# Down weights of the last FFN prepared by ScalarE and VectorE instead of GpSimd, and a block of VectorE work placed behind the last expert item

## The chip, the cores and the metric

One Trainium2 chip, all 8 cores, one launch. Each core runs the same program on its own share: core pairs share a batch element, and each core owns 128 of its 256 tokens. The time is the device time of the slowest core in microseconds (us), the median of several executions. Engines are called TensorE (PE in the profile; PEld are its weight loads), VectorE (DVE), ScalarE (ACT), GpSimd (POOL) and SyncE (SP, which here issues most DMAs).

## The reference, cut to what matters

```python
x = x + xattn(layernorm(x), ctx)            # 16 heads, 8 kv heads, 256 tokens
x = x + moe_ffn(layernorm(x))               # 8 experts (176 wide), top 2, and a shared one (352 wide)
x = x + mamba(ctx, z=layernorm(x))          # scan over ctx; y * silu(z), columns of y are the state channels
x = x + fp8_ffn(layernorm(x))               # 256 -> 768 -> 256

def _quantized_matmul(x, w, scale):
    wq = w.astype(jnp.float8_e4m3fn).astype(x.dtype)
    y = jnp.einsum('bsi,io->bso', x, wq)
    return y * scale
def fp8_ffn(x):
    fuse = silu(qmm(x, gate_w, gate_scale)) * qmm(x, up_w, up_scale)
    return qmm(fuse, down_w, down_scale)
```

All in float32. A weight that is too large for the 8-bit format becomes NaN in the cast, so the kernel must find such weights and carry the NaN on.

## The kernel before, in words

The attention runs in 8 rounds of two heads, with the state scan of the third layer on VectorE and GpSimd beside it (up to about 100 us). Then comes the mixture stage, which the change touches. It has ten items, `ITEMS` (line 68): five chunks of 352 hidden columns (the shared expert first, then four pairs of experts) for the OTHER 128 tokens, then the same five for the OWN tokens. OWN tokens are the ones whose result this core writes; OTHER tokens are needed only because the gate of the third layer mixes all tokens of the batch element into the core's rows.

For item m TensorE runs `gate_up(m)` (line 444: 8 matmuls), then `hid_transposes(m - 1)` (line 456: 3) and `down(m - 2)` (line 466: 6). `gate_up(m)` waits for `h_ready` of item m - 2 and the transposes for that of their own item. ScalarE applies the SiLU (`hid_silu`, line 671) and copies the transposed block back (`hid_copy`, line 679). VectorE multiplies SiLU, routing weight and up product (`hidden`, line 933, signalled by `h_ready`). All engines execute in program order, and semaphores tie them together. There is no planner: the order is written out by hand.

VectorE fills the time between items with other work: the rounding of the three 8-bit weight matrices of the last FFN (`rounding`, line 834: six blocks of 768 columns, four steps each; `ROUND_ORDER` starts with blocks 4 and 5, the two halves of the down matrix `raw1[2]`). `ROUND_AT_ITEM` (line 73) says how many steps follow each item's product. At items 0, 1 and 3 there are also the OWN residual, a norm and the routing (`gates(OWN)`, line 903, some 17 small operations that wait twice for GpSimd's exponentials), at item 2 `sum_y` (line 802), at item 7 the residual and statistics of the OTHER tokens (`residual`, line 948), and at item 8 the overflow flag of the gate and up weights (line 855), the norm of the OTHER tokens (128 columns) and `gate_y(OTHER)` (line 956), which multiplies ScalarE's SiLU of that norm (`z_gate`, line 685) by the scan's result.

GpSimd does three things to each half of the down matrix once VectorE has rounded it: `overflow` (line 1024) multiplies it by 7.3e35 and then by 0 into `nan_part` and adds that to the weights, and `scale_down` (line 1034) multiplies the half by the row of column scales. ScalarE then multiplies each 128-row block by its row scale (`scale_rows`, line 689, at items 5 and 6). The exponentials of the OWN tokens' routing stand between the two halves in GpSimd's queue (lines 1084 to 1088).

Behind item 9 VectorE waits for the last down product, takes the OWN residual and its statistics (`keep_residual`, line 943), and the tail follows: norm, inverse root on GpSimd, SiLU on ScalarE, gated product, transposes, another norm, the FFN's 72 bfloat16 matmuls (line 518) and 12 float32 ones with the down matrix (line 535), and the output. `keep_clock` (line 307) puts matmuls without a use into TensorE's waits there. The order that the prediction follows, on ScalarE:

```python
for m in range(len(ITEMS) + 1):
    if m < len(ITEMS):
        hid_silu(m)
...
    if m >= 1:
        hid_copy(m - 1)
    if m in (5, 6):
        scale_rows(m - 5)
    if m == Z_OTHER_AT_ITEM:
        z_gate(OTHER, LN_Z_OTHER)
z_gate(OWN, LN_Z_OWN)
```

Of the kernel before, what the change touches and what calls it, by code (L numbers as in the profile page):

```python
# [10 lines left out]
ALU = mybir.AluOpType  # L11
# [3 lines left out]
P = 128  # L15
CORES = 8
B, T, D = 4, 256, 256
# [54 lines left out]
ROUND_STEPS = [(n, step) for n in ROUND_ORDER for step in range(4)]  # L72
ROUND_AT_ITEM = (0, 2, 3, 1, 4, 4, 4, 4, 2, 0)
assert sum(ROUND_AT_ITEM) == len(ROUND_STEPS)
ROUNDER = 1.5 * 2.0 ** 20
WARM = (4, 4, 1)
WARM_START = 5
Z_OTHER_AT_ITEM = 8


def build_program(nc, x, ctx_t, ctx_seq, wkv, wq, wo, ffn0, ffn1, small, mask, down_scale, bc_rows, out):
    stack = ExitStack()
    with stack:
# [3 lines left out]
        def sem(name):  # L87
            return stack.enter_context(nc.semaphore(name))
# [70 lines left out]
        kt_flat = kt[:, :, :].rearrange("p g t -> p (g t)")  # L159
        nan_part = kt_flat[:, 0:ROUND]  # L160
        hidt = pt[:, :, :, :, :].rearrange("p a s h t -> p (a s h t)")[:, 0:HT * CB * P].rearrange("p (k b t) -> p k b t", k=HT, b=CB)
# [15 lines left out]
        def small_(name):  # L177
# [40 lines left out]

        z_silu, round_step, q1_ready, x_middle, x_low, down_by_row, down_by_column = (
            sem(n) for n in ("z_silu", "round_step", "q1_ready", "x_middle", "x_low", "down_by_row", "down_by_column"))  # L220
        g1_filled, u1_filled, h1_silu, h1_ready, d1_done, out_ready = (
# [56 lines left out]
        def _(pe):  # L278
# [252 lines left out]

            pe.wait_ge(down_by_row, 2)
            for j in range(J1):
# [5 lines left out]
        def _(act):  # L539
# [149 lines left out]
            def scale_rows(half):  # L689
                act.wait_ge(down_by_column, half + 1)  # L690
                for j in range(half * J1 // 2, (half + 1) * J1 // 2):
                    w = raw1[2][:, j * D:(j + 1) * D]
                    last = nc.scalar.activation(w, w, ACT.Identity, scale=small_("u_scale")[:, j:j + 1])
                last.then_inc(down_by_row, 1)

            tokens_copy(OTHER)
# [3 lines that stand above are left out]
                if m == 2:  # L700
                    tokens_copy(OWN)
                if m >= 1:
                    hid_copy(m - 1)
                if m in (5, 6):
                    scale_rows(m - 5)
                if m == Z_OTHER_AT_ITEM:
                    z_gate(OTHER, LN_Z_OTHER)
            z_gate(OWN, LN_Z_OWN)
# [9 lines left out]
        def _(dve):  # L718
# [115 lines left out]
            def rounding(i):  # L834
# [18 lines left out]
                last.then_inc(round_step, 1)  # L853

            def overflow_flag():
                dve.wait_ge(round_step, len(ROUND_STEPS))
                both = largest[:, :, 0:2 * PART1 // ROUND]

                link(v_.tensor_scalar(both[:, 0, :], both[:, 0, :], 256.0 * ROUNDER, None, ALU.subtract))
                link(v_.tensor_tensor(both[:, 0, :], both[:, 0, :], both[:, 1, :], ALU.max))  # L860
                link(v_.reduce_max(nan_flag[:, :], both[:, 0, :], AX.X))
                v_.tensor_scalar(nan_flag[:, :], nan_flag[:, :], 7.3e35, 0.0, ALU.mult, ALU.mult).then_inc(nan_ready, 1)
# [100 lines left out]
            for m in range(len(ITEMS)):  # L963
# [4 lines left out]
                if m == 1:  # L968
                    normalise(LN_MOE_OWN, (OWN,))
                if m == 2:  # L970
                    sum_y()
                if m == 3:
                    gates(OWN)
                for i in range(ROUND_AT_ITEM[m]):
                    rounding(sum(ROUND_AT_ITEM[:m]) + i)
                if m == Z_OTHER_AT_ITEM - 1:
                    residual(OTHER, LN_Z_OTHER)
                if m == Z_OTHER_AT_ITEM:
                    overflow_flag()
                    normalise(LN_Z_OTHER, (OTHER,), P)  # L980
                    gate_y(OTHER)
            residual(OWN, LN_Z_OWN)
# [20 lines left out]
        def _(pool):  # L1003
# [15 lines left out]
            def inverse_root(n, first, last):  # L1019
                pool.wait_ge(mv_ready, n + 1)  # L1020
                r = rstd[:, first:last + 1]
                gp.tensor_tensor(r, r, neg_half[:, first:last + 1], ALU.pow).then_inc(rstd_ready, 1)  # L1022

            def overflow(n):

                k, at = divmod(n * ROUND, PART1)
                w = raw1[k][:, at:at + ROUND]
                pool.wait_ge(round_step, ROUND_STEPS.index((n, 3)) + 1)
                if n != ROUND_ORDER[0]:
                    pool.wait_ge(q1_ready, ROUND_ORDER.index(n))  # L1030
                link(gp.tensor_scalar(nan_part, w, 7.3e35, 0.0, ALU.mult, ALU.mult))
                gp.tensor_tensor(w, nan_part, w, ALU.add).then_inc(q1_ready, 1)

            def scale_down(half):
                if half == 0:
                    pool.wait_ge(dsc_in, 16)
                pool.wait_ge(q1_ready, half + 1)
                w = raw1[2][:, half * PART1 // 2:(half + 1) * PART1 // 2].rearrange("p (j d) -> p j d", d=D)
                gp.tensor_tensor(w, w, dscale[:, :].unsqueeze(1).to_broadcast([P, J1 // 2, D]), ALU.mult).then_inc(down_by_column, 1)

# [42 lines left out]
            add_y(PAIRS - 1)  # L1083
            overflow(ROUND_ORDER[0])
            scale_down(0)
            gate_exponentials(OWN)
            overflow(ROUND_ORDER[1])
            scale_down(1)
            inverse_root(LN_Z_OTHER, OTHER, OTHER)
# [82 lines left out]
```

## Time and profile before

| | |
|---|---|
| median of 3 runs | 162.85 us (162.46 to 162.90) |
| the profiled execution, its own time | 163.41 us |
| its span (slowest core, core 2) | 161.6 us; the eight cores lie between 153.8 and 161.6 |
| TensorE busy | 142.0 us (88%) |
| VectorE busy | 117.1 us (72%) |
| ScalarE busy | 73.5 us (45%) |
| GpSimd busy | 50.2 us (31%) |
| TensorE's mean granted clock | core 2 0.958, core 0 0.989, core 7 0.999 |
| chain that ended last, by engine | DVE 32%, PE 26%, DMA 13%, POOL 10%, issue 10%, ACT 6% |

Busy time says how much an engine worked, not whether it set the end. That is read from the timelines, where a row gives the start, the length, the operation, and in square brackets how long its engine sat idle before it and what ended the wait. The granted clock is a share of 2.4 GHz, so 0.50 is 1.2 GHz. All times below are from the start of the span of core 2, unless another core is named.

### The profile page before, as it was taken

How to read it: one execution, taken by the hardware profiler on the slowest of the kernel's cores; microseconds unless marked ns; L12 is line 12 of the kernel's file. 1: busy time of each engine (PE TensorE's matmuls, PEld its weight loads, DVE VectorE, ACT ScalarE, POOL GpSimd, SP SyncE). 2: the span in 40 equal slices, each digit the busy share in tenths (PEclk: the TensorE clock that was granted, in tenths of full speed). 3: DMA queues.
4: the chain of work that ended last, by engine and by line, in shares of the span. 5: the costliest groups of instructions: out<-in, count | busy, mean ns of one | idle time of the engine just before them, and what ended most of it. 6: DMA issues, size and time to landing. Idle time of an engine off the chain costs nothing.

```text
span 161.6 us, 2014 instructions; the slowest of 8 cores (153.8 to 161.6 us)
## 1 busy us (share of the span) xinstructions
PE 142.0 (88%) x636; PEld 102.4 (63%) x636; DVE 117.1 (72%) x278; ACT 73.5 (45%) x189; POOL 50.2 (31%) x42
## 2 busy tenths in 40 slices
PE   7836899999879999999999969899896899397793
PEld 5515557838566868677665846577574576286592
DVE  0691143899789698999949897999699999705531
ACT  3130256794977696959686302412253220210140
POOL 2100000002814445367369534529547001001100
PEclk9995569999999999999999999999999999969999
DMA  4889300599980099229999000000000000000000
GB/s 147 121 192 418 140 0 17 144 299 340 343 354 9 0 255 403 88 44 111 142 332 412 23 2 0 0 0 4 0 4 0 0 0 0 0 0 2 4 0 32
DMA packets 4653, 17.71 MB, mean 110 GB/s; under 512 B 514, under 2 KB 1698, under 8 KB 3746
## 3 DMA queue, kind: packets, MB, share of 16 engines
q1 hardware_dynamic: 4208, 17.00, 34.5%
q10 hardware_dynamic: 434, 0.57, 1.5%
q8 instruction: 5, 0.08, 0.2%
q14 instruction: 6, 0.05, 0.1%
HBM read 17.42 MB, written 0.16 MB: 109 GB/s over the span
## 4 chain that ended last, share of the span: by engine, by line
DVE 32%; PE 26%; DMA 13%; POOL 10%; issue 10%; ACT 6%; SPq 1%; POOLq 0%; DVEq 0%; ACTq 0%
DMA wq_sb<-in_wq 7%; DMA c_rows<-bc_rows 6%; PE bank L334 6%; PE bank L346 5%; POOL ring L1051 4%; DVE ring L792 4%; DVE prob L939 4%; DVE dtu L780 3%; PE bank L518 3%; PE bank L473 3%; PE bank L380 2%; PE bank L370 2%; DVE xc_th L843 2%; POOL ex L1058 2%; DVE raw_gate L847 2%
## 5 line engine op out<-in xcount | busy, mean ns | idle before, releaser
L1051 POOL TENSOR_TENSOR ring<-dtu,b_rows 128x1024 f32<-128x1024 f32 x8 | 22.9, 2864 | 41.1 <-DVE dtu L786 32.8
L792 DVE TENSOR_TENSOR_SCAN ring<-da,ring 128x1024 f32<-128x1024 f32 x8 | 24.1, 3018 | 3.4 <-POOL ring L1051 3.4
L452 PE MATMUL bank<-w,xnt 128*128 128x352 f32 x80 | 25.2, 460 | 0.0
L600 ACT ACTIVATE prob<-prob,s_min 128x256 f32<-128x256 f32 x32 | 15.9, 497 | 11.6 <-DVE s_min L818 11.6
L334 PE MATMUL bank<-xnt,wq_sb 128*128 128x256 f32 x64 | 17.0, 413 | 3.1 <-DMA wq_sb<-in_wq 3.1
L452 PEld LDWEIGHTS bank<-w,xnt 128*128 128x128 f32 x80 | 15.0, 189 | 7.0
L548 ACT ACTIVATE pt<-bank 128x512 f32<-128x512 f32 (+1 forms) x26 | 13.5, 549 | 12.2 <-PE bank L463 12.2
L346 PE MATMUL bank<-kt,qt 128*128 128x256 f32 x64 | 17.0, 413 | 0.7 <-ACT qt L548 0.7
L334 PEld LDWEIGHTS bank<-xnt,wq_sb 128*128 128x128 f32 x64 | 13.1, 207 | 5.5 <-DMA wq_sb<-in_wq 3.5
L380 PE MATMUL bank<-wo_sb,ot 128*128 128x256 f32 x64 | 15.7, 388 | 0.9 <-ACT ot L548 0.9
L473 PE MATMUL bank<-w,pt 128*128 128x256 f32 (+1 forms) x60 | 16.1, 412 | 0.0
L370 PE MATMUL bank<-pt,vv 128*128 128x512 f32 x32 | 15.2, 598 | 0.5 <-ACT pt L548 0.5
L818 DVE CUSTOM_DVE_ANT_0 prob<-bank,mask_bias 128x256 f32<-128x256 f32 x32 | 12.0, 420 | 4.9 <-PE bank L346 4.7
L346 PEld LDWEIGHTS bank<-kt,qt 128*128 128x128 f32 x64 | 13.1, 208 | 3.3 <-ACT qt L548 1.4
L593 ACT ACTIVATE da<-dtt,acoef 128x255 f32<-128x255 f32 x32 | 14.2, 498 | 2.0 <-DVE dtu L786 2.0
L1022 POOL TENSOR_TENSOR rstd<-rstd,neg_half 128x1 f32<-128x1 f32 (+1 forms) x6 | 3.8, 638 | 33.3 <-DVE rstd L735 33.3
L380 PEld LDWEIGHTS bank<-wo_sb,ot 128*128 128x128 f32 x64 | 11.6, 190 | 4.0 <-ACT ot L548 1.6
L1064 POOL TENSOR_TENSOR ypair<-ypair,ring 128x512 f32<-128x512 f32 x7 | 8.9, 1266 | 13.8 <-DVE ring L799 13.8
L473 PEld LDWEIGHTS bank<-w,pt 128*128 128x128 f32 (+1 forms) x60 | 11.6, 206 | 1.5
L831 DVE TENSOR_SCALAR prob<-prob,s_inv 128x256 f32<-128x256 f32 x32 | 11.0, 406 | 0.3
L677 ACT ACTIVATE prob<-bank 128x352 f32<-128x352 f32 x10 | 4.6, 462 | 14.0 <-PE bank L452 14.0
L360 PEld LDWEIGHTS bank<-sm,prob 128*128 128x128 f32 x64 | 7.3, 141 | 4.8 <-issue 3.2
(140 smaller groups left out, 209.5 us busy)
## 6 DMA issues: line engine op xcount, KB each, us to landing
w<-in_ffn SPq DMA_DIRECT2D x5, 1088.0 KB, 13.4
b_rows<-bc_rows SPq DMA_DIRECT2D x4, 512.0 KB, 6.1
wo_sb<-in_wo SPq DMA_DIRECT2D x1, 2048.0 KB, 14.9
wq_sb<-in_wq SPq DMA_DIRECT2D x1, 1024.0 KB, 13.7
c_rows<-bc_rows SPq DMA_DIRECT2D x4, 256.0 KB, 8.9
wq_sb<-in_wq SPq DMA_DIRECT2D x1, 768.0 KB, 12.8
raw_down<-in_ffn SPq DMA_DIRECT2D x1, 768.0 KB, 16.0
raw_gate<-in_ffn SPq DMA_DIRECT2D x1, 768.0 KB, 16.5
```

Source lines behind the costliest of these rows:

```text
L334: last = mm(bank[2][:, h * T:(h + 1) * T], wq_sb[:, half, d, w], xnt[:, d, :], start=d == 0, stop=d == DB - 1)
L346: last = mm(bank[3 + h][:, tb * T:(tb + 1) * T], qt[:, g % 2, h, tb * P:(tb + 1) * P], kt[:, g, :], start=True, stop=True)
L370: last = mm(bank[7][:, :], vv[:, s, g * P:(g + 1) * P], pt[:, g % 2, s, :, :].rearrange("p h t -> p (h t)"), start=s == 0, stop=s == ST - 1)
L380: last = mm(sums[tb][:, 0:D], ot[:, g, h, tb * P:(tb + 1) * P], wo_sb[:, 2 * g + h, :], start=g == 0 and h == 0, stop=g == G - 1 and h == 1)
L452: last = mm(bank[2 + 2 * n + m % 2][:, 0:CH], xnt[:, d, tb * P:(tb + 1) * P], w0[k][:, at:at + CH], start=d == 0, stop=d == DB - 1)
L473: last = mm(sums[tb][:, 0:D], hidt[0:rows, m % HT, n, :], w0[k][0:rows, DOWN_AT + n * D:DOWN_AT + (n + 1) * D], start=m == ITEMS_OF[tb][0] ...
L548: return nc.scalar.activation(dst, src, ACT.Copy, scale=scale)
L593: nc.scalar.activation(da[:, p % 2, i, e, 1:T], dtt[:, e, 1:T], ACT.Exp, scale=acoef[:, e, v:v + 1]).then_inc(da_ready, 1)
L600: last = nc.scalar.activation(p, p, ACT.Exp, bias=s_min[:, i:i + 1], scale=-1.0, accum_out=s_sum[:, i:i + 1])
L792: v_.tensor_tensor_scan(chained, da[:, p % 2, :, :, :].rearrange("p n e l -> p (n e l)"), chained, 0.0, ALU.mult, ALU.add).then_inc(scanne ...
L818: last = v_.tensor_tensor_reduce(out=prob[:, g % PR, h, tb, :], in0=bank[3 + h][:, tb * T:(tb + 1) * T], in1=mask_bias[:, :], scale=-(floa ...
L1051: gp.tensor_tensor(ring[:, p % 2, :, :, :], dtu[:, :, :].unsqueeze(1).to_broadcast([P, 2, ET, T]), b_rows[:, at:at + 2, :].unsqueeze(2).to ...
```

## The change

GpSimd no longer touches the down weights. The product with 7.3e35 goes to ScalarE, ahead of its row scaling, and each half has a `nan_part` of its own. The product of that with 0, added to the weights, goes to VectorE as `mark_overflow` behind items 4 and 6. The column scaling goes to VectorE too (`scale_columns`), now after the row scaling. `sum_y`, the norm and the gate of the OTHER tokens and the overflow flag move from items 2 and 8 to behind item 9's product, the column scaling behind them. ScalarE's `scale_rows` moves from items 5 and 6 to 3 and 5, and its `z_gate(OTHER)` from item 8 to behind the loop. The roundings are dealt out anew.

```diff
--- before.py
+++ after.py
@@ -70,12 +70,15 @@
 
 ROUND_ORDER = (4, 5, 0, 1, 2, 3)
 ROUND_STEPS = [(n, step) for n in ROUND_ORDER for step in range(4)]
-ROUND_AT_ITEM = (0, 2, 3, 1, 4, 4, 4, 4, 2, 0)
+ROUND_AT_ITEM = (0, 3, 3, 1, 3, 4, 3, 3, 4, 0)
 assert sum(ROUND_AT_ITEM) == len(ROUND_STEPS)
 ROUNDER = 1.5 * 2.0 ** 20
 WARM = (4, 4, 1)
 WARM_START = 5
-Z_OTHER_AT_ITEM = 8
+
+ROWS_AT_ITEM = (3, 5)
+MARKS_AT_ITEM = (4, 6)
+RESIDUAL_AT_ITEM = 7
 
 
 def build_program(nc, x, ctx_t, ctx_seq, wkv, wq, wo, ffn0, ffn1, small, mask, down_scale, bc_rows, out):
@@ -157,7 +160,7 @@
         HID, HT = 4, 2
         hid = prob[:, :, :, :, :].rearrange("p a h t n -> p (a h t n)")[:, 0:HID * CB * P].rearrange("p (k n) -> p k n", k=HID)
         kt_flat = kt[:, :, :].rearrange("p g t -> p (g t)")
-        nan_part = kt_flat[:, 0:ROUND]
+        nan_part = [kt_flat[:, i * ROUND:(i + 1) * ROUND] for i in range(2)]
         hidt = pt[:, :, :, :, :].rearrange("p a s h t -> p (a s h t)")[:, 0:HT * CB * P].rearrange("p (k b t) -> p k b t", k=HT, b=CB)
         qt_flat = qt[:, :, :, :].rearrange("p a h t -> p (a h t)")
         x_left = qt_flat[:, 0:D].rearrange("p (d t) -> p d t", d=DB)
@@ -216,8 +219,8 @@
             sem(n) for n in ("g_filled", "u_filled", "h_silu", "cm_ready", "h_ready", "ht_filled", "ht_ready", "d_done"))
         nan_ready, zeros_ready, silu_loaded = sem("nan_ready"), sem("zeros_ready"), sem("silu_loaded")
 
-        z_silu, round_step, q1_ready, x_middle, x_low, down_by_row, down_by_column = (
-            sem(n) for n in ("z_silu", "round_step", "q1_ready", "x_middle", "x_low", "down_by_row", "down_by_column"))
+        z_silu, round_step, x_middle, x_low, down_by_row, down_ready = (
+            sem(n) for n in ("z_silu", "round_step", "x_middle", "x_low", "down_by_row", "down_ready"))
         g1_filled, u1_filled, h1_silu, h1_ready, d1_done, out_ready = (
             sem(n) for n in ("g1_filled", "u1_filled", "h1_silu", "h1_ready", "d1_done", "out_ready"))
 
@@ -529,7 +532,7 @@
                     for i in range(0 if pair == 2 else 1, 3):
                         hidden_part(pair, n, i)
 
-            pe.wait_ge(down_by_row, 2)
+            pe.wait_ge(down_ready, 2)
             for j in range(J1):
                 pe.wait_ge(h1_ready, j // 2 + 1)
                 last = mm(bank[0][:, 0:D], hid1[:, j, :], raw1[2][:, j * D:(j + 1) * D], start=False, stop=j == J1 - 1)
@@ -687,7 +690,11 @@
                 nc.scalar.activation(yz[:, tb, :], xn[:, tb, 0:P], ACT.Silu).then_inc(z_silu, 1)
 
             def scale_rows(half):
-                act.wait_ge(down_by_column, half + 1)
+
+                n = ROUND_ORDER[half]
+                act.wait_ge(round_step, ROUND_STEPS.index((n, 3)) + 1)
+                w = raw1[2][:, half * PART1 // 2:(half + 1) * PART1 // 2]
+                link(nc.scalar.activation(nan_part[half], w, ACT.Identity, scale=7.3e35))
                 for j in range(half * J1 // 2, (half + 1) * J1 // 2):
                     w = raw1[2][:, j * D:(j + 1) * D]
                     last = nc.scalar.activation(w, w, ACT.Identity, scale=small_("u_scale")[:, j:j + 1])
@@ -701,10 +708,9 @@
                     tokens_copy(OWN)
                 if m >= 1:
                     hid_copy(m - 1)
-                if m in (5, 6):
-                    scale_rows(m - 5)
-                if m == Z_OTHER_AT_ITEM:
-                    z_gate(OTHER, LN_Z_OTHER)
+                if m in ROWS_AT_ITEM:
+                    scale_rows(ROWS_AT_ITEM.index(m))
+            z_gate(OTHER, LN_Z_OTHER)
             z_gate(OWN, LN_Z_OWN)
 
             act.wait_ge(xt_filled, XT_FP8 + 1)
@@ -851,6 +857,18 @@
                     last = v_.tensor_tensor_reduce(out=rounded, in0=expo, in1=w, scale=1.0, scalar=0.0, op0=ALU.subtract, op1=ALU.max,
                                                    accum_out=largest[:, 1, n:n + 1])
                 last.then_inc(round_step, 1)
+
+            def mark_overflow(half):
+
+                dve.wait_ge(down_by_row, half + 1)
+                w = raw1[2][:, half * PART1 // 2:(half + 1) * PART1 // 2]
+                link(v_.scalar_tensor_tensor(w, nan_part[half], 0.0, w, ALU.mult, ALU.add))
+
+            def scale_columns():
+                dve.wait_ge(dsc_in, 16)
+                for half in range(2):
+                    w = raw1[2][:, half * PART1 // 2:(half + 1) * PART1 // 2].rearrange("p (j d) -> p j d", d=D)
+                    v_.tensor_tensor(w, w, dscale[:, :].unsqueeze(1).to_broadcast([P, J1 // 2, D]), ALU.mult).then_inc(down_ready, 1)
 
             def overflow_flag():
                 dve.wait_ge(round_step, len(ROUND_STEPS))
@@ -967,18 +985,19 @@
                     multiply_c(PAIRS - 1)
                 if m == 1:
                     normalise(LN_MOE_OWN, (OWN,))
-                if m == 2:
-                    sum_y()
                 if m == 3:
                     gates(OWN)
                 for i in range(ROUND_AT_ITEM[m]):
                     rounding(sum(ROUND_AT_ITEM[:m]) + i)
-                if m == Z_OTHER_AT_ITEM - 1:
+                if m in MARKS_AT_ITEM:
+                    mark_overflow(MARKS_AT_ITEM.index(m))
+                if m == RESIDUAL_AT_ITEM:
                     residual(OTHER, LN_Z_OTHER)
-                if m == Z_OTHER_AT_ITEM:
-                    overflow_flag()
-                    normalise(LN_Z_OTHER, (OTHER,), P)
-                    gate_y(OTHER)
+            normalise(LN_Z_OTHER, (OTHER,), P)
+            sum_y()
+            gate_y(OTHER)
+            overflow_flag()
+            scale_columns()
             residual(OWN, LN_Z_OWN)
             normalise(LN_Z_OWN, (OWN,), P)
             gate_y(OWN)
@@ -1021,23 +1040,6 @@
                 r = rstd[:, first:last + 1]
                 gp.tensor_tensor(r, r, neg_half[:, first:last + 1], ALU.pow).then_inc(rstd_ready, 1)
 
-            def overflow(n):
-
-                k, at = divmod(n * ROUND, PART1)
-                w = raw1[k][:, at:at + ROUND]
-                pool.wait_ge(round_step, ROUND_STEPS.index((n, 3)) + 1)
-                if n != ROUND_ORDER[0]:
-                    pool.wait_ge(q1_ready, ROUND_ORDER.index(n))
-                link(gp.tensor_scalar(nan_part, w, 7.3e35, 0.0, ALU.mult, ALU.mult))
-                gp.tensor_tensor(w, nan_part, w, ALU.add).then_inc(q1_ready, 1)
-
-            def scale_down(half):
-                if half == 0:
-                    pool.wait_ge(dsc_in, 16)
-                pool.wait_ge(q1_ready, half + 1)
-                w = raw1[2][:, half * PART1 // 2:(half + 1) * PART1 // 2].rearrange("p (j d) -> p j d", d=D)
-                gp.tensor_tensor(w, w, dscale[:, :].unsqueeze(1).to_broadcast([P, J1 // 2, D]), ALU.mult).then_inc(down_by_column, 1)
-
             def times_b(p):
                 if p == 0:
                     pool.wait_ge(dt_ready, 1)
@@ -1081,11 +1083,7 @@
             gate_exponentials(OTHER)
             inverse_root(LN_MOE_OWN, OWN, OWN)
             add_y(PAIRS - 1)
-            overflow(ROUND_ORDER[0])
-            scale_down(0)
             gate_exponentials(OWN)
-            overflow(ROUND_ORDER[1])
-            scale_down(1)
             inverse_root(LN_Z_OTHER, OTHER, OTHER)
             inverse_root(LN_Z_OWN, OWN, OWN)
             inverse_root(LN_FP8, OWN, OWN)
```

## Rows read from the trace of the kernel before

**Rows 1.** Chain that ended last, core 2, 138 us on: start, length, what
```profile
138.51 0.18 DVE largest L859
...
139.26 0.27 DVE xn L740
...
139.76 0.46 ACT prob L677
140.24 0.72 DVE prob L939 x2
...
141.55 4.23 PE bank L473 x12
145.80 0.44 DVE bn L729
...
151.08 0.45 PE bank L286 x2
...
152.17 4.23 PE bank L518 x72
156.40 2.66 PE bank L535 x12
```

**Rows 2.** Timeline of ScalarE, core 2: start, length, engine, line, operation
```profile
118.23 1.29 ACT L693 ACTIVATE raw_down<-raw_down,sm 128x256 f32<-128x256 f32 x3
...
139.55 0.31 ACT L687 ACTIVATE yz<-xn 128x128 f32<-128x128 f32 x1 [6.56 <-DVE xn L740]
```

**Rows 3.** Timeline of TensorE's matmuls, core 2, items 5 to 9
```profile
114.17 2.53 PE L452 MATMUL bank<-w,xnt 128*128 128x352 f32 x8
...
123.04 0.55 PE L463 MATMUL bank<-sm,prob 128*128 128x128 f32 x3 [1.56 <-DVE prob L939]
...
129.60 2.53 PE L452 MATMUL bank<-w,xnt 128*128 128x352 f32 x8
...
133.60 2.53 PE L452 MATMUL bank<-w,xnt 128*128 128x352 f32 x8
...
137.04 1.46 PE L473 MATMUL bank<-w,pt 128*128 128x256 f32 x6
141.00 0.55 PE L463 MATMUL bank<-sm,prob 128*128 128x128 f32 x3 [2.50 <-DVE prob L939]
```

**Rows 4.** Timeline of GpSimd, core 2, mixture stage
```profile
111.26 1.82 POOL L1039 TENSOR_TENSOR raw_down<-raw_down,dscale 128x768 f32<-128x768 f32 x1
...
120.09 1.98 POOL L1032 TENSOR_TENSOR raw_down<-kt,raw_down 128x768 f32<-128x768 f32 x1
```

**Rows 5.** Timeline of VectorE, core 2, mixture stage
```profile
96.39 0.14 DVE L907 COPY lg<-bank 128x10 f32<-128x10 f32 x1
...
97.28 0.22 DVE L917 TENSOR_TENSOR eq<-eq,sm 128x64 f32<-128x64 f32 x1
...
99.61 0.57 DVE L939 SCALAR_TENSOR_TENSOR prob<-prob,cm,bank 128x352 f32<-128x352 f32 x1
...
103.69 0.55 DVE L843 TENSOR_SCALAR xc_th<-raw_down 128x768 int32<-128x768 int32 x1
...
111.44 1.72 DVE L917 TENSOR_TENSOR eq<-eq,sm 128x64 f32<-128x64 f32 x1
...
126.09 0.56 DVE L843 TENSOR_SCALAR xc_th<-raw_gate 128x768 int32<-128x768 int32 x1
...
129.84 0.56 DVE L843 TENSOR_SCALAR xc_th<-raw_up 128x768 int32<-128x768 int32 x1
```

**Rows 6.** Durations by line on VectorE (ns, min/median/max), core 2
```profile
L845 DVE TENSOR_SCALAR xc_th<-xc_th x6: 553/560/2039, 104.3 to 134.2; 128x768 f32<-128x768 f32 x6
...
L847 DVE CUSTOM_DVE_ANT_0 raw_down<-raw_down,xc_th x2: 951/951/951, 106.2 to 117.1; 128x768 f32<-128x768 f32 x2
...
L780 DVE SCALAR_TENSOR_TENSOR dtu<-dtu,dtt x8: 681/692/693, 29.1 to 36.9; 128x512 f32<-128x512 f32 x8
```

**Rows 7.** Timeline of TensorE's matmuls, core 0
```profile
135.16 2.76 PE L473 MATMUL bank<-w,pt 128*128 128x256 f32 x12
```

**Rows 8.** By stretch, core 2: PE, PEld, DVE, ACT, POOL busy, clock, DMA
```profile
120.00:124.00 4.00, 2.44 (x11) 1.51 (x11) 3.96 (x4) 0.84 (x2) 3.84 (x3) 1.00 0.00 0
143.00:144.00 1.00, 1.00 (x4) 0.82 (x3) 0.00 (x0) 0.00 (x0) 0.00 (x0) 0.50 0.00 0
```

## The prediction

> **What bounds the kernel now.** I read the chain of waits first, backwards from the end. In the stretch from the last items to the tail it runs through VectorE's small normalisation at 139.26, ScalarE's SiLU of the last item at 139.76, VectorE's two gated products at 140.24, twelve down matmuls at 141.55, and the statistics of the residual at 145.80 [rows 1]. Nothing of the last item's arithmetic needs that normalisation. ScalarE's timeline shows why it is there: ScalarE executes in order, and `z_gate(OTHER)`, placed at m = 8, waits 6.56 us for `xn`; the SiLU of item 9 stands behind it [rows 2]. TensorE's timeline then shows the price. The gate/up matmuls of successive items start 4.00 us apart when nobody waits (129.60 and 133.60), item 9's were finished at about 136.1, and TensorE idles 2.50 us before the last transposes at 141.00 [rows 3]. From items 5 to 9 the starts lie 133.60 - 114.17 = 19.43 us apart, where four undisturbed periods make 16.00: 3.43 us lost, 1.56 of it in one wait for VectorE's product [rows 3].
>
> Why VectorE was late is in GpSimd's rows beside its own. L917, a product of 64 columns, took 0.22 us for the first token block and 1.72 us for the second, when it ran beside GpSimd's 1.82 us column scaling; L845, 0.56 us in the median of its six, took 2.04 once [rows 6]. Undisturbed, four rounding steps and one item's product take 129.84 - 126.09 = 3.75 us [rows 5], less than TensorE's 4.00. So this stage is bound by TensorE, with stalls from a VectorE that is held up; at its end it is bound by a queue position on ScalarE.
>
> **GpSimd's part goes.** Two multiplications, two additions and two column scalings leave GpSimd. With them go the lengthened operations of VectorE, some 1.5 us each for L917 and L845. The router exponentials of the OWN block no longer queue behind the column scaling, so `gates(OWN)` should take what `gates(OTHER)` took, 99.61 - 96.39 = 3.22 us [rows 5]. In `gates(OTHER)` L917, with two SBUF inputs, ran its 0.22 us at 97.28 while GpSimd's exponential was under way [rows 5], so I charge nothing for that overlap. The Trainium skill ("SBUF — State Buffer", Who interferes with whom) has a VectorE operation with two SBUF inputs block until a GpSimd operation that reads SBUF is done. By that rule the products would be held until the exponential ends, up to some 1.4 us in this second gate as well; the trace does not agree there, though L917's 1.72 us beside the column scaling fits it.
>
> **What VectorE gets.** `mark_overflow` is a scalar-tensor-tensor of 768 columns in SBUF, twice. At 512 columns the same form takes 0.69 us (L780); the nearest row of 768 columns with two inputs in SBUF is the rounding's third step (L847) with 0.951 us [rows 6]. I take 0.95, and 0.97 with its wait. `scale_columns` is two tensor-tensors of 768, by the same row 0.95 each, with their starts some 0.87 apart, so 1.75 together. Bounds: 0.6 each (a rounding step over 768 columns of one input takes 0.55 [rows 5]) and 2.0 each (L1039, the same work on GpSimd, 1.82 [rows 4]). I stay with 0.95, since it is VectorE's own row for two inputs.
>
> **What ScalarE gets.** Two `nan_part` activations of 768 columns. Three of 256 columns take 1.29 us in a row [rows 2]; the upper bound is that 1.29, the lower 0.43. I take 0.85. Each half then occupies ScalarE 2.2 us, behind a transposed-block copy, in items whose period is 4.00. The next SiLU may start 0.2 us late; VectorE isn't waiting for it. I count it as nothing; the cover is VectorE's roundings, and without it each half would cost 0.2.
>
> **The new order, rolled forward.** VectorE's first rounding stays at 103.69 [rows 5]. With 0.60, 0.60, 0.99 and 1.07 from start to start of a rounding's four steps and 0.49 to 0.62 for a product (together the 3.75 above), item 2's product comes at 105.8, item 3's at 108.6, the gates end at 112.4, and item 4's product starts at 113.3. TensorE needs it only when item 5's gate/up matmuls, started at 114.17, are through at about 116.6. Gate/up then starts every 4.00 us: item 9's at 130.17. VectorE follows: item 5's product at 117.2 (four pieces, one of them a mark), 6 at 120.8, 7 at 125.0 (the second mark), 8 at 129.4 (the residual of OTHER lies ahead), 9 at 133.2. TensorE, by its own offsets, ends item 7's down matmuls 4.90 us after the start of item 9's gate/up (137.04 + 1.46 - 133.60 [rows 3]), at 135.1. The product of item 9 ends at 133.8, so it is 1.1 to 1.3 us early, and the 2.50 us wait is gone too. Core 0, whose clock stayed up, did the twelve last matmuls in 2.76 us where core 2 took 4.23 [rows 1, 7]. With that figure, and the transposes' 0.4 beside the end of item 7, TensorE is done at 138.0, against 145.77: 7.8 us earlier, made of 3.43 (stalls), 2.9 (the last wait and what was around it) and 1.47 (clock).
>
> **The moved block.** Behind item 9's product VectorE now has: normalise 0.3 and `sum_y` 0.8 (to 134.9); `gate_y` needs ScalarE's SiLU, which stands behind `hid_copy(9)`, so it starts at 136.2 and ends at 136.5; the flag, four small operations from 138.51 to 139.26 [rows 1], 0.75, to 137.2; `scale_columns` 1.75, to 139.0. Only then comes `residual(OWN)`. TensorE's result has been there since 138.0, so VectorE becomes the bound by 1.0 us: the statistics start at 139.0 instead of 145.80, a gain of **6.8 us**. The tail behind them has no edit and I carry it over. The profiled execution took 163.41 us (span 161.6 and 1.8 around it), giving 156.6; the median of the three runs, 162.85, is 0.56 lower, giving **156.05**. I say 156.1.
>
> **Queues passed.** No DMA is moved. The column scale's load is long over. The waits added are VectorE's for `down_by_row`, which ScalarE gives at about 111.9 and 119.5 against marks at 116.2 and 124.1, so nothing queues behind them, and TensorE's for `down_ready`, 15 us before use. GpSimd's remaining inverse roots have nothing ahead of them.
>
> **Rivals.**
> 1. *The clock falls in the tail.* VectorE being last leaves TensorE idle for some 1.15 us after its four clock-keeping products, before a tail already full of short waits. For it: the clock stood at 0.50 in 143 to 144 after the 2.50 us wait [rows 8]. Against: it stayed at 1.00 around the 1.56 us wait [rows 8], and on core 0 the same 2.50 us cost nothing. Price from the two L473 groups [rows 1, 7]: 4.23 - 2.76 = 1.47 us for one slow stretch; if it is as long as here, some 3.5 us, half of that, 1.75: 157.5 to 157.9. 18%. The Trainium skill ("TensorE: Matmul & The Clock Gate", Part 1: The HAM clock gate) has the half clock as the default that activity releases and idleness brings back; by that rule the idle tail makes this rival likely, by the 1.56 us row it is not.
> 2. *VectorE's new work is dearer.* At 1.9 for a mark or a scaling, item 9's product comes 1.9 us later, TensorE waits 0.6, and the scalings add 1.9 (the block then ends near 141.5): 158.5. No row of VectorE undisturbed is that slow. 8%.
> 3. *VectorE's new work is cheaper, and TensorE covers it.* At 0.6 a scaling it ends near 138.3, TensorE decides, 138.0: 155.1 to 155.4. 5%.
> 4. *It doesn't lift the queue.* If item 9's product were held by something else, only the 3.43 us of stalls would go: 159.4. Against: the wait of 6.56 names `xn`. 3%.
> 5. *Slower.* The clock stays at 1.2 GHz from the idle stretch at 139 to the end. The tail's matmuls in the chain, 0.45 (L286), 4.23 (L518) and 2.66 (L535) [rows 1], come to 7.34 us and would double: 156.05 + 7.34 = 163.4. It decides once the slow stretch covers the gain of 6.8 us in such work. Against: the 1.47 us lost at half speed put the slow stretch of core 2 at some 3 to 3.5 us. 2%; a shorter one that lands near no change, 2%.
> The forecast keeps 62%.
>
> **Range and chances.** A slowest core whose clock had not fallen would gain 1.47 less, 5.3 us: 157.5, which is inside the range. Taking in rivals 1 and part of 2 above and rival 3 below gives 155.1 to 158.4. About 0.3% (0.5 us) is what a measurement of this kernel tells from no change. Faster: 0.96; same 0.02; slower 0.02.
>
> **What would show it.** Right: no wait of TensorE over 0.3 us between 114 and the last down matmul; L917 at 0.22 both times; the last SiLU in ScalarE's queue right behind its matmuls; `z_gate(OTHER)` behind the last hidden copy; the statistics' releaser being VectorE's own scaling, about 1 us behind TensorE. Wrong: a gap at 133 to 135 in TensorE's row (step of item 9's product), marks over 1.1 us (step of prices), PEclk below 9 in the last ten slices (rival 1), or a statistics start outside 138.5 to 140.

## The result and the profile after

The changed kernel takes **155.23 us** (median of 4 runs, 154.0 to 156.4), the kernel before 162.88 beside it: a ratio of 0.953, 95% interval 0.942 to 0.965, a gain of 7.65 us. Forecast were 156.1 and 6.8. A second set of runs gave 155.55 us and again 0.953 (0.948 to 0.959). Ratios here and below, and the last median of the table, leave out the runs in which a whole die was disturbed; the other medians are over all runs.

The page of the changed kernel, its slowest core (core 3, span 152.1): busy time of the engines, and the granted clock in 40 slices.

```profile
PE 137.6 (91%) x636; PEld 101.4 (67%) x636; DVE 114.5 (75%) x282; ACT 75.0 (49%) x191; POOL 40.8 (27%) x36
...
PEclk9997899999999999999999999999999999998799
```

GpSimd fell from 50.2 to 40.8 us busy, VectorE from 117.1 to 114.5 although it took 3.6 us of work over (two marks of 0.95, and 1.73 for the scalings). What it lost are lengthened operations: on core 2 before, six of them beside GpSimd's work took 6.0 us more than their normal time. The slices of the clock show the last down matmuls at full clock, which [rows 8] had at half, and a dip in the fourth and third last slice.

The matmuls of core 3, which answer to [rows 3]:

```profile
127.48 2.53 PE L455 MATMUL bank<-w,xnt 128*128 128x352 f32 x8
...
131.91 0.49 PE L466 MATMUL bank<-sm,prob 128*128 128x128 f32 x3
132.23 2.76 PE L476 MATMUL bank<-w,pt 128*128 128x256 f32 x12
...
137.04 0.70 PE L502 MATMUL bank<-xs,sm 128*128 128x256 f32 x2 [1.15 <-DVE xs L963]
```

Between item 4 and the last down matmul the timeline has no bracket at all, so no wait. The transposes at 131.91 follow item 9's gate/up by 4.43 us (they followed by 7.40 before), and the twelve down matmuls take 2.76 us, as on core 0 before [rows 7]. Behind them is the new wait, 1.15 us for VectorE.

VectorE of the same core, which answers to [rows 5], and a row of GpSimd beside it:

```profile
101.01 0.55 DVE L849 TENSOR_SCALAR xc_th<-raw_down 128x768 int32<-128x768 int32 x1
...
107.36 0.23 DVE L935 TENSOR_TENSOR eq<-eq,sm 128x64 f32<-128x64 f32 x1
...
112.84 0.56 DVE L851 TENSOR_SCALAR xc_th<-xc_th 128x768 f32<-128x768 f32 x1
113.31 0.95 DVE L865 SCALAR_TENSOR_TENSOR raw_down<-kt,raw_down 128x768 f32<-128x768 f32 x1
...
130.30 0.70 DVE L957 SCALAR_TENSOR_TENSOR prob<-prob,cm,bank 128x176 f32<-128x176 f32 x2
...
133.22 0.29 DVE L978 TENSOR_TENSOR yz<-yz,ys 128x128 f32<-128x128 f32 x1 [1.18 <-ACT yz L690]
...
134.09 1.82 DVE L871 TENSOR_TENSOR raw_down<-raw_down,dscale 128x768 f32<-128x768 f32 x2
135.82 0.42 DVE L735 BATCH_NORM_STATS2 bn<-bank 128x6 f32<-128x256 f32 x1
```

```profile
107.20 1.65 POOL L1060 TENSOR_TENSOR ex<-bases,lx 128x8 f32<-128x8 f32 x1
```

L935 is the old L917: 0.23 us, where it had been 1.72, although GpSimd's exponential runs beside it. L851 is the old L845 at 0.56. L865 is a mark: 0.95. The product of item 9 ends at 131.0, the gate waits 1.18 us for ScalarE, the two scalings take 1.82, and only then come the statistics. From the first rounding (101.01) to these statistics (135.82) it is 34.81 us; before it was 145.80 - 103.69 = 42.11.

ScalarE, which answers to [rows 2]:

```profile
106.79 0.83 ACT L697 ACTIVATE kt<-raw_down 128x768 f32<-128x768 f32 x1
107.66 1.31 ACT L700 ACTIVATE raw_down<-raw_down,sm 128x256 f32<-128x256 f32 x3
...
128.86 0.46 ACT L680 ACTIVATE prob<-bank 128x352 f32<-128x352 f32 x1 [1.99 <-PE bank L455]
...
132.43 0.49 ACT L551 ACTIVATE pt<-bank 128x384 f32<-128x384 f32 x1 [1.14 <-PE bank L466]
132.82 0.30 ACT L690 ACTIVATE yz<-xn 128x128 f32<-128x128 f32 x1
```

The `nan_part` activation takes 0.83 us. The last SiLU (128.86) comes as soon as its matmuls are done, and the one of the OTHER gate (132.82) right behind the last hidden copy. The chain of waits names this path:

```profile
132.43 0.49 ACT pt L551
132.93 0.21 ACT yz L690
...
133.22 0.29 DVE yz L978
...
134.17 1.73 DVE raw_down L871 x2
135.91 0.35 DVE bn L735
```

It runs through ScalarE's copy and SiLU, VectorE's gate and the scalings to the statistics: VectorE's block is the bound, by the 1.15 us less the 0.37 that TensorE waits there in the kernel before too (core 0).

### The profile page after: what moved, and what is told of

Read it like the earlier page. It is cut to its first block, busy times and chain, and to the rows that moved or that the text cites. A ratio compares the mean times of both kernels' runs of the same rounds, so it can differ in the third digit from the quotient of the medians.

```text
span 152.1 us, 2014 instructions; the slowest of 8 cores (147.6 to 152.1 us)
## 1 busy us (share of the span) xinstructions
PE 137.6 (91%) x636; PEld 101.4 (67%) x636; DVE 114.5 (75%) x282; ACT 75.0 (49%) x191; POOL 40.8 (27%) x36
## 4 chain that ended last, share of the span: by engine, by line
PE 45%; DVE 19%; DMA 14%; POOL 8%; ACT 6%; issue 5%; SPq 1%; DVEq 0%; POOLq 0%
PE bank L455 11%; DMA wq_sb<-in_wq 7%; PE bank L476 7%; DMA c_rows<-bc_rows 7%; PE bank L337 6%; POOL ring L1053 5%; PE bank L349 4%; DVE ring L798 4%; DVE dtu L786 4%; PE bank L521 3%; PE bank L383 3%; PE bank L373 2%; PE bank L466 2%; DVE prob L824 2%; PE bank L538 2%
## 5 line engine op out<-in xcount | busy, mean ns | idle before, releaser
L349 PE MATMUL bank<-kt,qt 128*128 128x256 f32 x64 | 15.2, 381 | 0.7 <-ACT qt L551 0.7
L476 PE MATMUL bank<-w,pt 128*128 128x256 f32 (+1 forms) x60 | 14.5, 379 | 0.0
L349 PEld LDWEIGHTS bank<-kt,qt 128*128 128x128 f32 x64 | 12.0, 190 | 2.6 <-ACT qt L551 1.1
L476 PEld LDWEIGHTS bank<-w,pt 128*128 128x128 f32 (+1 forms) x60 | 10.7, 191 | 1.1
```

The lines of the kernel that those rows point to most:

```text
L349: last = mm(bank[3 + h][:, tb * T:(tb + 1) * T], qt[:, g % 2, h, tb * P:(tb + 1) * P], kt[:, g, :], start=True, stop=True)
L476: last = mm(sums[tb][:, 0:D], hidt[0:rows, m % HT, n, :], w0[k][0:rows, DOWN_AT + n * D:DOWN_AT + (n + 1) * D], start=m == ITEMS_OF[tb][0] ...
```

## One yardstick for the experiments

The time of a run is that of its slowest core, and this varies by some us with what happens ahead of the mixture stage: on the eight cores of the changed kernel VectorE's first rounding came between 96.97 and 101.01 us. From VectorE's first rounding of a down block to its statistics behind item 9 the cores agree much better. The difference of these two rows of VectorE's timeline, for all eight cores of each profile, and the same to the last row (the tail):

| kernel | stage, us | tail, us | median, us | ratio (95%) |
|---|---|---|---|---|
| before | 40.50 (2 cores), 42.05 to 42.20 (6) | 13.29 | 162.9 | 1 |
| changed | 34.81 (8) | 13.29 (6), 13.68 (2) | 155.23 | 0.953 (0.942 to 0.965) |
| block alone moved | 38.66 (8) | 13.29 | 159.66 | 0.976 (0.973 to 0.980) |
| GpSimd alone relieved | 35.68 (7), 35.84 | 13.29 | 155.98 | 0.950 (0.945 to 0.955) |
| scalings in the tail | 34.02 (6), 34.47, 34.76 | 13.29 | 155.39 | 0.947 (0.942 to 0.953) |
| the same, and products at the start | 34.02 (5), 34.47 (3) | 13.29 | 155.14 | 0.955 (0.946 to 0.964) |
| idle GpSimd work | 39.74 (8) | 13.29 (5), 13.85 to 13.91 (3) | 160.50 | 0.988 (0.978 to 0.997) |
| the same ahead of the exponentials | 40.82 (6), 41.76, 41.85 | 13.28 | 161.65 | 0.992 (0.987 to 0.996) |
| flag first | 34.16 (7), 34.62 | 13.28 | 155.76 | 0.948 (0.936 to 0.961) |
| eight clock keepers | 34.81 (8) | 13.28 | 155.66 | 0.964 (0.954 to 0.975) |
| scalings doubled | 36.55 (7), 37.00 | 13.59 to 14.77 (8) | 156.07 (3 runs) | 0.972 (0.959 to 0.985) |

Before, the six long stages are the six cores whose clock fell in the last down matmuls; the two at 40.50 kept it. "Eight clock keepers" and "scalings doubled" ran on another chip than the rest of the table, beside runs of the kernel before with a median of 162.8; a kernel with the changed kernel's stage has a ratio of 0.964 there, not 0.953, so compare the ratios of these two rows with each other only.

## The experiments

The theory: two causes, GpSimd's work that holds VectorE up, and the SiLU of item 9 behind `z_gate(OTHER)`; afterwards VectorE's block is the bound. The rivals: one cause alone makes the gain, or TensorE is the bound throughout.

**The changed kernel again**, beside its variants.

> The changed kernel itself, timed beside the versions that take it apart. Both theories: 155.2 us (154.0 to 156.4), some 7.6 us below the kernel before; no core waits over 0.3 us for VectorE's products between items 4 and 9, and the slow clock, where a core has it, lies in the tail behind the 1.15 us wait.

It came out at 155.55 us, with the stage of 34.81 us on six cores and 35.27 and 35.60 on two whose clock was low from 90 to 94 us, just ahead of the stage; the tail was long on two cores (13.69 and 13.96).

**The block alone.**

```diff
# kernel before, ScalarE and VectorE
-                if m == Z_OTHER_AT_ITEM:
-                    z_gate(OTHER, LN_Z_OTHER)
+            z_gate(OTHER, LN_Z_OTHER)
...
-                if m == Z_OTHER_AT_ITEM:
-                    overflow_flag()
-                    normalise(LN_Z_OTHER, (OTHER,), P)
-                    gate_y(OTHER)
+            normalise(LN_Z_OTHER, (OTHER,), P)
+            gate_y(OTHER)
+            overflow_flag()
```

> The kernel before with one edit: flag, norm and gate of the OTHER tokens go behind item 9's product, z_gate(OTHER) behind ScalarE's loop; GpSimd keeps the down weights. Theory A (two causes, which add up in part): the 2.50 us wait ahead of the last transposes shrinks to some 0.7 us, because VectorE is still late by GpSimd's stalls, no slow clock in the last down matmuls, the stalls of 3.43 us stay: about 159.5 us, a gain of 3.3. Rival B (the queue position alone makes the gain): 156 or less. Rival C (GpSimd alone makes it): 162 or more.

Measured: 159.66 us, stage 38.66 on every core. TensorE:

```profile
127.52 0.55 PE L463 MATMUL bank<-sm,prob 128*128 128x128 f32 x3 [0.66 <-DVE prob L938]
...
138.76 0.55 PE L463 MATMUL bank<-sm,prob 128*128 128x128 f32 x3 [0.65 <-DVE prob L938]
139.15 2.76 PE L473 MATMUL bank<-w,pt 128*128 128x256 f32 x12
```

The wait of 2.50 us is 0.65, the waits in the middle of the stage stay (0.66 at 127.52), and the down matmuls are back at 2.76 on all cores. So the queue position is a cause, of 1.84 us on a core that keeps its clock (40.50 to 38.66) and 3.5 on one that had lost it. Both rivals fall.

**GpSimd alone.**

```diff
# changed kernel
+                if m == 8:
+                    z_gate(OTHER, LN_Z_OTHER)
-            z_gate(OTHER, LN_Z_OTHER)
...
+                if m == 2:
+                    sum_y()
...
+                if m == 8:
+                    overflow_flag()
+                    normalise(LN_Z_OTHER, (OTHER,), P)
+                    gate_y(OTHER)
-            normalise(LN_Z_OTHER, (OTHER,), P)
-            sum_y()
-            gate_y(OTHER)
-            overflow_flag()
             scale_columns()
```

> The changed kernel with the block put back: flag, norm and gate of the OTHER tokens at item 8, sum_y at item 2, z_gate(OTHER) at m = 8 ahead of the last SiLU; GpSimd stays out of it. Theory A: the stalls are gone, a wait of some 1.2 us ahead of the last transposes comes back, but the VectorE block behind item 9 holds the scalings alone and is covered: about 155.8 us, 0.5 above the changed kernel. Rival B (the queue position makes the gain): 159 or more. Rival C: 155.2, no difference.

Measured: 155.98 us, stage 35.68. TensorE, then ScalarE:

```profile
127.67 2.53 PE L455 MATMUL bank<-w,xnt 128*128 128x352 f32 x8
...
133.70 0.55 PE L466 MATMUL bank<-sm,prob 128*128 128x128 f32 x3 [1.44 <-DVE prob L958]
134.09 2.76 PE L476 MATMUL bank<-w,pt 128*128 128x256 f32 x12
```

```profile
132.25 0.31 ACT L690 ACTIVATE yz<-xn 128x128 f32<-128x128 f32 x1 [5.18 <-DVE xn L747]
132.46 0.45 ACT L680 ACTIVATE prob<-bank 128x352 f32<-128x352 f32 x1
```

The SiLU of item 9 (132.46) again stands behind the gate's (132.25), which waited 5.18 us, and TensorE waits 1.44. Yet this costs only 0.87 us of stage against the changed kernel, since VectorE reaches the norm earlier and its block behind item 9 is short. And the statistics wait for TensorE:

```profile
136.88 0.43 DVE L736 BATCH_NORM_STATS2 bn<-bank 128x6 f32<-128x256 f32 x1 [1.50 <-PE bank L476]
```

The two causes overlap: alone they give 1.84 and 4.82 us on a core with its clock, together 5.69. This kernel also keeps the new dealing of the roundings, which was not run by itself, so the 4.82 us are those of GpSimd and the dealing together; the next experiment puts GpSimd's share back without touching the dealing. The medians differ by 0.4 to 0.75 us and the ratios overlap, so the timing by itself doesn't separate these two kernels; the stage rows do.

**Idle work on GpSimd.**

```diff
# changed kernel, GpSimd; started by the rounding steps of the two down halves
             gate_exponentials(OWN)
+            idle_work(0)
+            idle_work(1)
...
+                link(gp.tensor_scalar(two, one, 1.0, 0.0, ALU.mult, ALU.mult))
+                link(gp.tensor_tensor(two, one, two, ALU.add))
+                link(gp.tensor_tensor(two, two, one, ALU.mult))
```

`one` and `two` are 768 columns each of the values' buffer, which is free by then.

> The changed kernel plus six GpSimd operations of the old kinds and sizes (768 columns: one multiplication, one addition, one product per half) on scratch that nobody reads, started by the same rounding steps but behind the OWN router's exponentials; nothing waits for them. Theory A (GpSimd's work beside it holds VectorE up, with no dependence): VectorE's operations beside them grow by up to 1.5 us each, some 3 to 5 us in all, more than the 1 to 2.6 us of slack, so TensorE waits again and the time is 157 to 160 us. Rival (before, VectorE was late through the order of the work and its waits only): 155.5, and every row of VectorE as in the changed kernel.

Measured: 160.50 us, half a us above the top of the expected range, stage 39.74 on all eight cores, 4.93 us longer with nothing that depends on the added work. GpSimd, VectorE and TensorE on core 3:

```profile
105.98 1.81 POOL L1051 TENSOR_TENSOR vv<-vv 128x768 f32<-128x768 f32 x1
107.86 2.48 POOL L1052 TENSOR_TENSOR vv<-vv 128x768 f32<-128x768 f32 x1
...
112.61 1.99 POOL L1051 TENSOR_TENSOR vv<-vv 128x768 f32<-128x768 f32 x1
```

```profile
103.60 0.23 DVE L935 TENSOR_TENSOR eq<-eq,sm 128x64 f32<-128x64 f32 x1
...
105.19 0.72 DVE L946 TENSOR_TENSOR ex<-ex,rk 128x8 f32<-128x8 f32 x1 [0.52 <-POOL ex L1071]
...
106.33 1.48 DVE L949 TENSOR_SCALAR cm<-ex,r 128x8 f32<-128x8 f32 x1
107.73 0.95 DVE L853 CUSTOM_DVE_ANT_0 raw_down<-raw_down,xc_th 128x768 f32<-128x768 f32 x1
...
108.60 0.70 DVE L957 SCALAR_TENSOR_TENSOR prob<-prob,cm,bank 128x176 f32<-128x176 f32 x2
109.22 1.94 DVE L857 CUSTOM_DVE_ANT_0 raw_down<-xc_th,raw_down 128x768 f32<-128x768 f32 x1
...
112.86 2.56 DVE L865 SCALAR_TENSOR_TENSOR raw_down<-kt,raw_down 128x768 f32<-128x768 f32 x1
```

```profile
116.08 0.55 PE L466 MATMUL bank<-sm,prob 128*128 128x128 f32 x3 [1.83 <-DVE prob L957]
...
133.01 0.55 PE L466 MATMUL bank<-sm,prob 128*128 128x128 f32 x3 [1.75 <-DVE prob L957]
```

L949 works on 8 columns and takes 1.48 us, until GpSimd's addition (105.98 + 1.81) is done; L857 (109.22) takes 1.94, until 0.8 us after GpSimd's product ends at 110.34; a mark takes 2.56. L949 has one tensor input, so it is not only operations with two that are held. In the other direction L853, which began first, kept its 0.95 and GpSimd's product took 2.48 instead of 1.8. L957 (108.60), whose second input is in PSUM, ran undisturbed beside it. So in these rows whoever begins first holds the other up for the whole operation. This agrees with the Trainium skill ("SBUF — State Buffer", Who interferes with whom), which calls the port pair of VectorE and GpSimd an exclusive lock. The rows that speak otherwise are those beside the exponentials: L935 at 103.60 took 0.23 here too, as in the prediction's row. Added up, VectorE's operations beside GpSimd's six took 5.9 us more than normal, and all but 1.0 us of that reached the end of the stage.

**The same work ahead of the exponentials.** The edit is the order `idle_work(0)`, `gate_exponentials(OWN)`, `idle_work(1)`.

> As the run with six idle GpSimd operations, but the first three stand ahead of the OWN router's exponentials in GpSimd's queue, as the real ones did before. Theory A: the exponentials come some 2 to 3 us later on top, VectorE waits for them in the gates, 158 to 161 us, 1 us or so above the other order. Rival (the queue position costs nothing): the same time as the other order. If GpSimd's work beside VectorE costs nothing at all: 155.5 to 156.5.

Measured: 161.65 us, stage 40.82, 1.08 us above the other order. VectorE's wait for the exponentials on the slowest core, and TensorE's longest wait:

```profile
115.78 0.17 DVE L946 TENSOR_TENSOR ex<-ex,rk 128x8 f32<-128x8 f32 x1 [1.03 <-POOL ex L1071]
```

```profile
125.53 0.55 PE L466 MATMUL bank<-sm,prob 128*128 128x128 f32 x3 [3.17 <-DVE prob L957]
```

So GpSimd's work costs 4.93 us by holding VectorE up, and its order 1.1 us more. That 1.1 is not the queue alone: VectorE waits 1.03 us for the exponentials where it waited 0.52 (the row at 105.19 above), and its lengthened operations add up to 6.5 us instead of 5.9, because other ones now stand beside GpSimd's work. The slow clock that followed the 3.17 us on seven cores has no part in the 40.82: core 5, which kept its clock, has 40.81.

**The scalings in the tail.**

```diff
# changed kernel, VectorE; scale_columns(half) does one half
             overflow_flag()
-            scale_columns()
             residual(OWN, LN_Z_OWN)
...
             normalise(LN_FP8, (OWN,))
+            scale_columns(0)
...
             v_.tensor_tensor(x_parts[2], x_left, x_parts[1], ALU.subtract).then_inc(x_low, 1)
+            scale_columns(1)
```

> The changed kernel with the two column scalings moved on into VectorE's waits of the tail: one behind the last norm, one behind the last piece of x. Theory A (VectorE's block is the bound behind item 9, by 0.85 us): the statistics follow TensorE's last down matmul at once, TensorE's 1.15 us wait becomes 0.3, and the time falls by 0.85 us to 154.4, or by a little more if fewer cores have the slow clock in the tail. Rival: the scalings are late for the tail's own small products (each 0.95 us in a wait of 1.43 and one of 1.15) and nothing is gained: 155.2.

VectorE of its slowest core:

```profile
137.39 0.43 DVE L735 BATCH_NORM_STATS2 bn<-bank 128x6 f32<-128x256 f32 x1 [0.86 <-PE bank L476]
...
142.53 0.95 DVE L871 TENSOR_TENSOR raw_down<-raw_down,dscale 128x768 f32<-128x768 f32 x1
...
144.78 0.95 DVE L871 TENSOR_TENSOR raw_down<-raw_down,dscale 128x768 f32<-128x768 f32 x1
```

The statistics now wait 0.86 us for TensorE, both scalings lie in waits, the stage is 34.02 and the tail is as long as before. That is the 0.8 us that VectorE's block had cost, and no core had the slow clock in the tail. The median, 155.39, is 0.16 below the changed kernel's on the same chip where 0.85 was expected, and the ratios overlap: the better version by its rows, not by its timing.

**The flag first** (`overflow_flag()` ahead of `gate_y(OTHER)`).

> The changed kernel with the overflow flag moved ahead of gate_y(OTHER), into VectorE's wait of 1.18 us for ScalarE's SiLU. Theory A (VectorE's block is the bound): the block ends 0.75 us earlier, the undisturbed cores take 146.3 instead of 147.0 us, the median falls by about 0.7 to 154.8. Rival (TensorE is the bound behind item 9): no change, 155.5.

The stage fell to 34.16, by 0.65 of the 0.75 expected; the fastest core took 146.4 us. The median did not follow (155.76 where 154.8 was expected; the slowest cores of its profile had a slow clock at the start).

**The scalings doubled** (two more products of 768 columns on scratch behind them).

> The changed kernel with VectorE's two scalings doubled: two more products of the same size on scratch behind them. Theory A (VectorE's block sets the end of the stage): undisturbed cores take 1.75 us more, 148.8 instead of 147.0, TensorE waits 2.9 us instead of 1.15, the slow clock of the tail shows on most cores, and the median is 157.2 or up to 1 us more. Rival (TensorE is the bound, the block has room): 155.6 to 156.2.

The stage grew by 1.74 us on seven cores: the block is the bound. The time does not show it. The median of 156.07, of three runs, is where the rival put it and not at 157.2, and the ratio is 0.008 (some 1.3 us) above that of the eight clock keepers on the same chip, with intervals that overlap. So the rows decide here, and they decide for the block. TensorE of its slowest core:

```profile
137.98 0.70 PE L502 MATMUL bank<-xs,sm 128*128 128x256 f32 x2 [2.89 <-DVE xs L963]
...
140.05 1.92 PE L312 MATMUL bank<-sm 128*128 128x128 f32 x8
```

After 2.89 us without work the clock fell on all eight cores, and the four products without a use (eight in the row, which counts two for each) took 1.92 us instead of 1.06. The tail cost 0.3 to 1.5 us more.

**Eight clock keepers** (`WARM = (8, 4, 1)`).

> The changed kernel with eight instead of four products without a use behind the last down matmul: TensorE's wait of 1.15 us before the residual's copy is filled by them to about 0.1. If that wait is what brings the slow clock into the tail (seen on two of eight cores in each of two profiles of the changed kernel, on none where the wait was 0.37 us), no core shows it, and the median falls by up to 0.4 us, 155.2 to 155.5; VectorE's rows stay as they are. Rival: the slow clock in the tail stays on some cores, 155.5.

TensorE's wait was 0.26 us, the tail 13.28 on all eight cores, and the stage unchanged. The median (155.66) doesn't show the 0.4 us. One profile of eight cores would be thin, as only 7 of 32 had the long tail with the wait of 1.15 us; but the tail was short on all 56 cores of the seven profiles in which this wait is 0.50 us or less.

**Products without a use at the start**, on the version with the scalings in the tail: `keep_clock(8)` between `fill(0)` and `queries(0)`.

> The version with the column scalings in the tail plus eight products without a use on TensorE between the first key block and the first queries, where it waits 2 to 3 us for the query weights. If the spread of the slowest core (147 to 154 us) comes from the slow clock that follows this wait, few cores show a granted clock under 0.98, the slowest core falls to about 150 and the median to some 152 us. Rival: the slow clock at the start has another origin or the added products delay the queries: 155.4 or more.

This missed: 155.14 us, and cores of 153.6 us remain. Core 3:

```profile
12.71 3.49 PE L312 MATMUL bank<-sm 128*128 128x128 f32 x16
16.04 1.89 PE L337 MATMUL bank<-xnt,wq_sb 128*128 128x256 f32 x8
```

and core 7, which reached its first rounding last, at 103.26:

```profile
13.17 3.62 PE L312 MATMUL bank<-sm 128*128 128x128 f32 x16
```

On these two cores the added products began late, ran at half speed (core 6 took 1.95 us for the same sixteen), and the queries stood behind them. The record of the granted clock reads 1.00 on core 7 at that time, so here the lengths of the rows show the slow stretch and the mean clock of 0.988 does not. Read by rows, the slow start goes with the late cores: in the four profiles of the changed kernel and of the versions with the scalings in the tail, the 13 cores with products or first queries at half speed begin the stage at 99.22 to 103.37 us, the 19 others at 96.62 to 99.14. The added products left two such cores instead of four, and the slowest core is still one of them. How much of its delay is the clock and how much the late loads behind which it stood isn't settled.

## Why the prediction was right, and where it was off

- *GpSimd holds VectorE up.* Shown by the idle work: 4.9 us. The forecast named two lengthened rows; there were six on core 2 (L843 twice at 1.23 instead of 0.56, L913 0.77 instead of 0.23, L917, L845, and L847 once at 2.07 instead of 0.95), 6.0 us in all. The sum did not need them, since it rolls the undisturbed durations forward. The exponential beside L917 indeed costs nothing; this is its row before, beside L917 at 97.28:

```profile
97.12 1.65 POOL L1058 TENSOR_TENSOR ex<-bases,lx 128x8 f32<-128x8 f32 x1
```
- *The prices.* Mark 0.95 (0.95 taken), `nan_part` 0.83 (0.85), both scalings 1.73 from start to start (1.75), gates of OWN 106.44 to 109.68 and so 3.24 (3.22).
- *The order rolled forward.* In the time of [rows 5] (add 2.68), item 9's product came at 132.98 (133.2), TensorE was done at 137.67 (138.0), the statistics came at 138.50 (139.0). The step that was off is TensorE's offset: 4.9 us from gate/up to the end of item 7's down matmuls was read from a row in which item 8's transposes had still waited for their product. Undisturbed it is 4.58 (130.60 + 1.46 - 127.48). ScalarE's copy and SiLU, and so the gate and the block, moved forward with it.
- *VectorE becomes the bound by 1.0 us.* It was 0.79 (34.81 less the 34.02 without the scalings), and TensorE's wait 1.15 as foreseen. The doubled and the moved scalings both show it.
- *The slow clock.* The last down matmuls run at full clock on all cores, which gives back the 1.47 us on the six that had lost them. Rival 1 did happen, on 2 of 8 cores in each profile of the changed kernel, but a slow stretch cost 0.39 to 0.67 us there, not 1.47 to 1.75, because it fell on the clock keepers and short products ([rows 1] have the long ones later). Core 3 by stretch (its length, busy PE, PEld, DVE, ACT, POOL, then the granted clock):

```profile
136.00:138.00 2.00, 0.92 (x4) 0.68 (x4) 1.26 (x5) 0.23 (x1) 0.55 (x1) 1.00 0.00 0
140.00:142.00 2.00, 2.00 (x8) 1.51 (x7) 0.63 (x2) 0.04 (x1) 0.51 (x1) 0.50 0.00 0
```

- *Size.* The gain was 7.65 us against 6.8, the time 155.23 against 156.1. The stage gave 7.3 on a core like core 2 (42.11 to 34.81), 0.5 above the forecast: 0.3 from TensorE's offset, and 0.2 because the gate and the flag took 0.87 up to the first scaling (133.22 to 134.09) instead of 1.05. The rest is within the runs' spread of 2.4 us and isn't traced further; the forecast's 0.5 us for what a measurement can tell was too small for this spread. 155.23 also lies in the range of rival 3 (155.1 to 155.4), so the time alone would not have told the forecast from it. The rows do: the scalings took 1.73 us, not 1.2, and TensorE waits for VectorE.
- *What the prediction did not see* is how much the two parts of the change overlap. It priced the queue position by the whole wait of 2.50 us. With GpSimd relieved it was worth 0.87 us of stage. Rival 4 put the kernel in which the queue stays and only the stalls go at 159.4; the version with GpSimd alone relieved came to 155.98, since the last wait shrank from 2.50 to 1.44 us by itself and the clock stayed up. The sum was spared this error because it takes both causes away at once.

## What to carry to other kernels

An engine that is "not the bottleneck" can set the pace by holding another up: look for operations of one form with two durations, and for what ran beside the long ones. Moving GpSimd's six operations to engines that were busier by share was right: they take 3.6 us on VectorE and 1.7 on ScalarE, and all but 0.79 us of that fell into time for which nobody waited. When two waits in a row are removed, price each with the other one gone. And when work is put behind the last item, roll the end of every engine forward: the one that is last now is where the next microsecond lies.

## What the runs showed of the hardware

- A VectorE operation of 8 columns took 1.48 us beside a GpSimd addition of 768 columns, and one with an input in PSUM was not touched (L957, 0.70 at 108.60). The exponentials of GpSimd (1.65 us long) held up nothing (L935 beside them: 0.23).
- Waits of 1.44 us (GpSimd alone relieved) and 1.83 us (idle work) of TensorE inside the stage were not followed by a slow clock in these profiles, one of 2.50 was on six of eight cores (before), one of 2.89 on all eight (scalings doubled), one of 3.17 on seven of eight (idle work ahead of the exponentials), and one of 1.15 in the tail on 7 of 32 cores in the four profiles that have it (both of the changed kernel, both with idle work). What else these cores did before the wait differs, so the list is of cases, not of a threshold.
- Cores whose stage agrees to 0.02 us differ by up to 7.5 us in their spans (146.4 to 153.9 with the flag first): most of the spread of these kernels arises before the first rounding.
- The record of the granted clock can miss a slow stretch: 1.00 on core 7 at 13.17, where sixteen matmuls took 3.62 us instead of 1.95.
